# A graph layer's node phase and general path: bias as one 16-bit matmul, two phases folded into their neighbours

**Profiler page.** One profiled execution on the slowest core, in us unless ns is written; L12 is line 12 of the kernel. 1 busy time (PEld: TensorE's weight loads), 2 busy tenths in 40 slices (PEclk: granted clock), 3 DMA queues, 4 the chain that ended last, 5 costly groups with the idle time before them and its releaser, 6 DMA issues. The chain is left out here.

```text
span 3141.3 us, 52301 instructions
## 1 busy us (share of the span) xinstructions
PE 2320.9 (74%) x16353; PEld 1731.3 (55%) x16353; DVE 1947.9 (62%) x4244; ACT 926.8 (30%) x1591; POOL 2096.6 (67%) x2094
## 2 busy tenths in 40 slices
PE   2788753888888888888885996477766677666773
PEld 1444442655655565555653765466655566555663
DVE  7887787988888888888852227323344433444335
ACT  1433302333333333333320112132233222332222
POOL 0134361777777777777776777577777777777774
PEclk7999956899999999999996996588888888888887
DMA  7512411111111111111115220311222222222221
GB/s 200 176 40 74 51 41 19 35 39 36 32 41 34 37 31 41 37 37 30 38 30 130 61 61 10 63 32 35 44 39 40 38 40 44 39 40 39 44 40 42
DMA packets 193505, 155.55 MB, mean 50 GB/s; under 512 B 95679, under 2 KB 167740, under 8 KB 193231
## 3 DMA queue, kind: packets, MB, share of 16 engines
q1 hardware_dynamic: 116399, 102.27, 12.8%
q0 software_dynamic: 67776, 43.36, 8.3%
q10 hardware_dynamic: 9216, 8.58, 0.9%
HBM read 121.90 MB, written 40.21 MB: 52 GB/s over the span
## 5 line engine op out<-in xcount | busy, mean ns | idle before, releaser
L1003 POOL DMA_INDIRECT router_src_sorted<-edge_src,edge_place x768 | 858.6, 1118 | 268.8 <-issue 247.7
L1609 POOL DMA_INDIRECT gather_rows<-router_table,gather_index x800 | 781.3, 977 | 244.6 <-issue 243.5
L1212 PE MATMUL ps_sums<-x_parts,counts 128*128 128x512 f16 x2450 | 632.4, 398 | 1.7 <-DVE sums L1115 1.7
L1640 PE MATMUL ps_hidden<-x1n_cols,w_sb 128*128 128x256 f32 (+1 forms) x1600 | 402.5, 417 | 298.0 <-ACT hidden L1676 292.0
L1640 PEld LDWEIGHTS ps_hidden<-x1n_cols,w_sb 128*128 128x128 f32 x1600 | 336.0, 215 | 360.7 <-ACT hidden L1676 301.0
L1163 ACT CAST counts<-ps_counts 128x800 f16<-128x800 f32 x400 | 329.3, 825 | 508.1 <-PE ps_counts L1200 502.2
L1212 PEld LDWEIGHTS ps_sums<-x_parts,counts 128*128 128x128 f16 x2450 | 313.9, 142 | 153.7 <-issue 32.4
L1727 DVE TENSOR_TENSOR slot_scores<-node_rows,slot_mask 128x328 f32<-128x328 f32 (+1 forms) x25 | 12.5, 498 | 590.0 <-DMA node_rows<-router_rows_sorted,router_starts 589.9
L1200 PE MATMUL ps_counts<-high_onehot,low_onehot 128*128 128x100 bf16 x3200 | 225.7, 217 | 180.6 <-DVE high_onehot L62 177.4
L1655 PE MATMUL ps_expert_out<-w_sb,hidden 128*128 128x256 f32 x1568 | 356.7, 381 | 0.0
L1655 PEld LDWEIGHTS ps_expert_out<-w_sb,hidden 128*128 128x128 f32 x1568 | 299.4, 191 | 50.7
(11 more groups left out here) (295 smaller groups left out, 3696.0 us busy)
## 6 DMA issues: line engine op xcount, KB each, us to landing
dst_low_spread<-router_dst_low SPq DMA_DIRECT2D x128, 256.0 KB
gather_rows<-router_table,gather_index POOLq DMA_INDIRECT x800
router_src_sorted<-edge_src,edge_place POOLq DMA_INDIRECT x768
router_rows_sorted<-gather_rows SPq DMA_DIRECT2D x50, 160.0 KB, 1.8
neighbour_sum<-sums SPq DMA_DIRECT2D x50, 128.0 KB, 2.8
xn_table<-x_rows SPq DMA_DIRECT2D x7, 896.0 KB
x_rows<-x_padded ACTq DMA_DIRECT2D x7, 896.0 KB
neigh_rows<-neighbour_sum SPq DMA_DIRECT2D x49, 128.0 KB
```

The lines of the kernel that those rows point to most:

```text
L1003: nc.gpsimd.indirect_dma_start(SL, bass.IndirectOffsetOnAxis(ap=at_, axis=0), what, None, bounds_check=CHUNKS * ROWS - 1, oob_is_err=False ...
L1212: mm = nc.tensor.matmul(pm[:, j, :], at[:, q, :, j * HB + k], xhl[:, k, :], start=k == 0, stop=k == NB - 1)
L1609: nc.gpsimd.indirect_dma_start(row_buf[:, q, j, :], None, TAB, bass.IndirectOffsetOnAxis(ap=ix[:, c, j:j + 1], axis=0)).then_inc(got[q], 16)
L1640: mm = nc.tensor.matmul(phid[:, g % 4, (t % 2) * W * P:(t % 2) * W * P + n], w1s[:, k, t // FT, (t % FT) * P:(t % FT + 1) * P], XT[:, k, m ...
```

**Timings so far.**

| what | value |
|---|---|
| median of three runs | 3154.16 us |
| the profiled execution's own time | 3143.06 us |
| its span | 3141.3 us |
| PE busy | 2320.9 us, 74% |
| DVE busy | 1947.9 us, 62% |
| ACT busy | 926.8 us, 30% |
| POOL busy | 2096.6 us, 67% |
| node phase, first and last scatter start | 1668.1 us, 2005.7 us |
| chain that ended last, largest share | POOL, gather_rows L1609, 25% |

**Task.**

```python
# node phase: SAGE layer plus a linear attention's output, both with a bias
neigh_mean = segment_sum(xn[src], dst) / maximum(deg, 1)[:, None]
out = relu(concatenate([xn, neigh_mean], -1) @ W + b)          # b: gnn_b
x1 = x + out / maximum(norm(out), 1e-12) + (mix(xn) + b_out)   # b_out

# router: attention over 131072 random edges and one loop of each node
h = (layernorm(x1) @ W_gat).reshape(M, 4, 4)
e = leaky_relu(a_src[src] + a_dst[dst], 0.2)
ee = exp(e - segment_max(e, dst)[dst])
agg = segment_sum(h[src] * ee / denom[dst], dst) + b_gat
# then layernorm, top 2 of 4 experts, two matmuls with gelu between, weighted sum
```

**Patch.** The shift's work is handed to the `max` pass and the own term's work to the `soft` pass, inside the pass's own branches, and the two phases they had are gone. `edge_pass` gets the functions and calls them at the end of its branches; `first` runs ahead of VectorE's branch. In the node phase the two biases are loaded to three rows (0, 32 and 64 of 65), split by VectorE into three bf16 parts, and added by one bf16 matmul with 65 rows instead of one fp32 matmul with one row.

```diff
-        def edge_pass(kind):
+        def edge_pass(kind, rest=None):
...
+                then_sync, then_vector, then_scalar, first = rest(st) if rest else (None,) * 4
                 block = phase(st)
...
                         sp.wait_ge(s["scat"], 16 * tiles)
+                        if then_sync:
+                            then_sync(sp)
...
                 def _(dve):
+                    if first:
+                        first(dve)
                     with where(dve, flag):
...
-            bias = sb(st, "bias_row", [1, 2 * D])
+            bf = sb(st, "bias_rows_f", [65, 2 * D])
+            bh = sb(st, "bias_part", [65, 2 * D], BF16)
+            bias = sb(st, "bias_rows", [65, 2 * D], BF16)
+            oneb = sb(st, "bias_ones", [65, P], BF16)
...
-                for to, fr in ((wg[:, :, :], gnn_w.rearrange("(j p) d -> p j d", p=P)), (bias[0:1, 0:D], gnn_b.unsqueeze(0)),
-                               (bias[0:1, D:2 * D], b_out.unsqueeze(0))):
+                sp.wait_ge(s["bz"], 1)
+                for to, fr in ((wg[:, :, :], gnn_w.rearrange("(j p) d -> p j d", p=P)), *((bf[32 * k:32 * k + 1, c * D:(c + 1) * D], fr.unsqueeze(0)) for k in range(3) for c, fr in ((0, gnn_b), (1, b_out)))):
                     sp.dma_start(to, fr).then_inc(s["w_in"], 16)
...
-                pe.wait_ge(s["w_in"], 48)
+                pe.wait_ge(s["w_in"], 16 * 7)
+                pe.wait_ge(s["bch"], 10)
...
-                    nc.tensor.matmul(pg[:, q, :], ones[0:1, :], bias[0:1, :], start=True, stop=True, skip_group_check=True)
+                    nc.tensor.matmul(pg[:, q, :], oneb[:, :], bias[:, :], start=True, stop=True, skip_group_check=True)
...
             def _(dve):
                 TT, TS = nc.vector.tensor_tensor, nc.vector.tensor_scalar
+                nc.vector.memset(bf[:, :], 0.0).then_inc(s["bz"], 1)
+                bl = chain(dve, s["bch"], 0, None)
+                bl(nc.vector.memset(bias[:, :], 0.0))
+                bl(nc.vector.memset(oneb[:, :], 1.0))
+                dve.wait_ge(s["w_in"], 16 * 7)
+                for k in range(3):
+                    bl(nc.vector.tensor_copy(bh[:, :], bf[:, :]))
+                    bl(nc.vector.tensor_copy(bias[32 * k:32 * k + 1, :], bh[32 * k:32 * k + 1, :]))
+                    if k < 2:
+                        bl(TT(bf[:, :], bf[:, :], bh[:, :], ALU.subtract))
                 dve.wait_ge(s["deg_in"], 16)
...
-        edge_pass("max")
-        with ExitStack() as st:
+        def shift_of_max(st):
             ms = sb(st, "score_max", [P, NB, 2 * GH])
...
-            block = phase(st)
...
-        edge_pass("soft")
-        with ExitStack() as st:
+        def own_term(st):
             own = sb(st, "own_scores", [P, NB, 2, GH])
...
-            block = phase(st)
...
+            def first(dve):
                 nc.vector.memset(ag[:, :, :], 0.0).then_inc(ag_z, 1)
                 dve.wait_ge(ag_z, 1)
...
+        edge_pass("max", shift_of_max)
+        edge_pass("soft", own_term)
```

More of the change, by code:

```diff
@@ L788, in _ @@
                             assert k[0] == L
+                        if then_vector:
+                            then_vector(dve)
                 @block.scalar
@@ L796, in _ @@
                                 nc.scalar.activation(pay[:, GW:PAY], wts[:, 1, :], ACT.Exp).then_inc(s["exp_ok"], 1)
+                        if then_scalar:
+                            then_scalar(act)
                 @block.tensor
@@ L1285, in build @@
             nin = [sem("node_in0"), sem("node_in1")]
-            names = ["w_in", "x_in", "deg_in", "deg", "mean", "nt_ps", "nt_ok", "g_ok", "r_ok", "u_ok", "sq", "ss", "nrm", "inv", "x1", "bn", "mv",
+            names = ["bz", "bch", "w_in", "x_in", "deg_in", "deg", "mean", "nt_ps", "nt_ok", "g_ok", "r_ok", "u_ok", "sq", "ss", "nrm", "inv", "x1", "bn", "mv",
                      "var", "std", "rstd", "xn", "xt_ps", "xt_ok", "h_ps", "h_ok", "att", "tab_out"]
@@ L1480, in build, with sync, vector @@
-        edge_pass("soft")
-        W = 2
-        with ExitStack() as st:
+            def sync(sp):
+                sp.dma_start(MXS[:, :, :], by_block(MAXT)).then_inc(m_in, 16)
+                sp.wait_ge(m_ch, 6)
+                sp.dma_start(by_block(MD), ms[:, :, :]).then_inc(m_out, 16)
+                sp.wait_ge(m_out, 16)
+            def vector(dve):
+                dve.wait_ge(m_in, 16)
+                link = chain(dve, m_ch, 0, 6)
+                link(nc.vector.tensor_tensor(MXS[:, :, :], MXS[:, :, :], T[:, :, GW:PAY], ALU.max))
+                link(nc.vector.tensor_tensor(MXS[:, :, :], MXS[:, :, :], AD[:, :, :], ALU.add))
+                link(nc.vector.tensor_scalar(m2[:, :, :], MXS[:, :, :], SLOPE, None, ALU.mult))
+                link(nc.vector.tensor_tensor(MXS[:, :, :], MXS[:, :, :], m2[:, :, :], ALU.max))
+                link(nc.vector.tensor_copy(ms[:, :, 0:GH], AD[:, :, :]))
+                link(nc.vector.tensor_copy(ms[:, :, GH:2 * GH], MXS[:, :, :]))
@@ L1484, in build @@
+            return sync, vector, None, None
+        def own_term(st):
             own = sb(st, "own_scores", [P, NB, 2, GH])
             ag_z, ag_in, o_ch, o_z, o_e = sem("general_zero"), sem("general_in"), sem("own_chain"), sem("own_z"), sem("own_exp")
-            block = phase(st)
[L1488 to L1502, removed]
+            def sync(sp):
+                sp.wait_ge(ag_z, 1)
+                sp.dma_start(ag[:, :, :], by_block(AGG)).then_inc(ag_in, 16)
+                sp.wait_ge(ag_in, 16)
+            def scalar(act):
+                act.wait_ge(o_z, 1)
+                nc.scalar.activation(own[:, :, 0, :], own[:, :, 1, :], ACT.Exp).then_inc(o_e, 1)
@@ L1503, in _, with vector @@
+            def first(dve):
                 nc.vector.memset(ag[:, :, :], 0.0).then_inc(ag_z, 1)
                 dve.wait_ge(ag_z, 1)
[L1505 to L1517, removed]
+            def vector(dve):
+                TT = nc.vector.tensor_tensor
+                link = chain(dve, o_ch, 0, 6)
+                link(TT(own[:, :, 0, :], T[:, :, GW:PAY], AD[:, :, :], ALU.add))
+                link(nc.vector.tensor_scalar(own[:, :, 1, :], own[:, :, 0, :], SLOPE, None, ALU.mult))
+                link(TT(own[:, :, 0, :], own[:, :, 0, :], own[:, :, 1, :], ALU.max))
+                TT(own[:, :, 1, :], own[:, :, 0, :], MXS[:, :, :], ALU.subtract).then_inc(o_z, 1)
+                dve.wait_ge(o_e, 1)
+                dve.wait_ge(ag_in, 16)
+                link(TT(ag[:, :, GW:PAY], ag[:, :, GW:PAY], own[:, :, 0, :], ALU.add))
+                hs_ = T[:, :, 0:GW].rearrange("p b (h e) -> p b h e", e=NE)
+                link(TT(hs_, hs_, own[:, :, 0, :].unsqueeze(3).to_broadcast([P, NB, GH, NE]), ALU.mult))
+                link(TT(ag[:, :, 0:GW], ag[:, :, 0:GW], T[:, :, 0:GW], ALU.add))
@@ L1520, in build @@
+            return sync, vector, scalar, first
+        edge_pass("max", shift_of_max)
+        edge_pass("soft", own_term)
+        W = 2
         PAIRS = (NB + W - 1) // W
```

**Effect.** Run time stayed within half a per cent, down by 0.25%.

| | before | after |
|---|---|---|
| median | 3155.28 us (17 runs, 3144.84 to 3160.57) | 3147.32 us (17 runs, 3135.75 to 3150.08) |
| after / before | | 0.9975, 95% interval 0.9965 to 0.9984 |
| profiled execution's own time | 3143.06 us | 3145.99 us |
| its span | 3141.3 us | 3143.9 us |
| PE busy | 2320.9 us | 2278.4 us |

The change made the kernel 0.25% faster, about 7.9 us, with 5 to 11 us in the interval. The prediction of 3149.6 us was 2.3 us too high, with a gain of 4.6 us; its range held the time. The outcome, faster by over 0.2%, is the one to which it gave a chance of 0.34; it had held a change within 0.2% for likelier (0.60).

The account below looks back on a forecast made before the run. The prediction took GpSimd's scatters to set the node phase's end and its gathers the pace afterwards. From 3154.2 us it took 4.1 us for two phases and 0.5 us for the earlier store: 3149.6 us, 8 in 10 between 3142 and 3156.

Parts of the forecast that it names:

- TensorE's chain is shorter, and that is hidden: Node phase: one bf16 bias pass per block saves TensorE about 45 us, less some 4 us; GpSimd's scatters keep their end.
- The tail behind the last scatter is fixed, so the store's move is worth 0.5 us: Node phase's end: drain ends 10.2 us after the last scatter's start regardless; storing about 40 us earlier gains about 0.5 us.
- up to 5 us more might come off: Node phase's end: if the tail is not fixed, it may give up to 5 us more; hence the range's lower bound.
- Two phases are worth 4.1 us: Barriers after the node phase: four phases take 8.2 us, 2.05 us each; dropping two gives about 4 us, memset kept.
- The store among the scatters might slow them: Node phase: about nine scatters at 2.83 instead of 0.97 us add 17 us, kernel about 3166 us; called unlikely.

**Why the prediction held in its range, and which term of it was wrong.**

**The main cause.** The kernel gained 7.9 us (ratio 0.9975, 0.9965 to 0.9984). About 5.4 us of it come from the table store's traffic, which no longer runs while GpSimd's last scatters have to land; about 3 us come from the two dropped phases. (From the node phase's first scatter to the last phase's first gather the trace has 8.2 us less with both, 5.2 us less with the bias part alone, 3.0 us less with the two phases folded in alone.) Before, the wait for the scatters ended 7.5 us after the last one had started, 0.3 us behind the landing of the store (2013.2 and 2012.9 us). In the changed kernel, whose bf16 bias matmul lets the store go out 48.5 us earlier counted from the first scatter, it ended 2.1 us after. With the bias part alone it was 2.2 us, and the kernel took 0.9982 of before (0.9967 to 0.9997). With the store held back to the last three scatters, and all else as changed, it was 8.8 us, 0.2 us behind the store's landing.

**TensorE's chain is shorter, and that is hidden: right.** The prediction said that one bf16 pass for two fp32 ones takes about 45 us out of TensorE's chain, less 4 us for splitting the bias, and that the scatters keep the phase's end all the same. A block went from 4.33 to 3.26 us, 52 us over the loop; the first bias matmul came 31.9 us after the first scatter instead of 28.6 us; VectorE was done 285.2 us after it instead of 333.7 us. So the chain became 48.5 us shorter, somewhat more than forecast. The 256 scatters took 337.6 us before and 337.8 us after. With 32 of them left out, the kernel before came only 2.2 us sooner to its last phase, the changed one 33.8 us: it was the second chain, close behind, that had set the end in the one and had gone from the other.

**The tail behind the last scatter is fixed, so the store's move is worth 0.5 us: wrong, and the step that failed.** The prediction saw that GpSimd's drain ended 10.2 us after the last scatter's start in this phase and 10.1 us in the phase before, and took the sum of wait and drain for a constant. From it came the 0.5 us, for which no sum was given. The agreement was chance. The wait follows the store and the drain does not: with 256 scatters the drain was 2513 ns in every kernel, whether the wait was 2.1 or 8.8 us. Two sums that agree, of parts that differ (7.7 us up to the drain and 2.5 us of drain here, 2.7 us and 7.4 us there), are no evidence for a fixed total; the parts should have been explained one by one. In the changed kernel's own run of that earlier phase, with the same drain of 7395 ns, the sum was 12.4 us. The term was forecast at 0.5 us and measured at 5.4 us. The prediction's own remark that up to 5 us more might come off was the truer reading. That its sum still came within 2.3 us is in part luck: this term was 5 us too small, the one for the phases 1 us too large, and the kernel before had a median 1.1 us higher over 17 runs than over the three that the sum started from.

The Trainium skill, on its page "DMA: Bandwidth & Descriptors", section "Queues, rings and completion order", says that the write with which a DMA counts up its semaphore lands only after every earlier write from that DMA engine, across its queues. The traces agree: in three kernels with the store near the end (before, with the phases folded in alone, and with the store held back) the wait ended 0.2 to 0.3 us after the store's landing; in a fourth, the changed kernel with its last 32 scatters left out, where the store went out 9 us ahead of the last scatter, 1.0 us after. That is one part of the tail; that the packets themselves ran late is the other. Before, the last scatter's packets ran up to 4.7 us after its start instead of 1.7 us, and its wait ended another 2.8 us later instead of 0.4 us. In the changed kernel with 32 scatters left out, the packets ran as early as without a store (1.7 us), and the wait still ended 3.6 us behind them. The same section of the Trainium skill says that an engine takes turns between its queues packet by packet; the traces show that the store's packets and the scatters' share those 4.7 us, but not in what order an engine took them. The Trainium skill's page "Perfetto Trace Analysis", section "DMA Instruction — SWDGE (GPSIMD)", says that the end recorded for a DMA issued by GpSimd is that of writing the descriptors, not of moving the data. Here too: a scatter is 0.97 us long in the rows, its last packet ran 1.7 us after its start, and the wait for it ended no sooner than 2.1 us after its start.

**Two phases are worth 4.1 us: right in kind, too large.** The prediction divided 8.2 us between five barriers by four phases and took 2.05 us for each of the two dropped. It was 3.0 to 3.3 us for both. The mean of 2.05 us held a phase of 2.7 us with a memset of 0.88 us in it; that memset was kept. The two phases that left the row took 1.9 us and, without the memset, 1.8 us, and the two that stayed grew by 0.4 us together. With the phases folded in alone, the five barriers' 8.2 us became 4.9 us for three. That kernel's time, 0.9996 of before (0.9982 to 1.0011), cannot show 3 us for sure.

**The store among the scatters might slow them: it did not.** The longest scatter was 1.68 us after the change and 2.83 us before. From first start to last the scatters took 337.6 and 337.8 us. A pause of 3.0 us on GpSimd begins 0.9 us behind the store's landing in the changed kernel, but it is not the store's: the kernel before has it at the same place, after the 226th scatter, and another after the 113th.

**What stays open.** Why GpSimd pauses for 3 us after every 113th scatter, and why its drain then goes by the scatters behind the last pause (2.5 us for 30, 7.4 us for 90, 9.1 us for 111). The counts fit in all seven kernels, but only three of them occur, and no kernel was made to change them on purpose. Phases with 49 transfers of another kind had drains of 4.7 and 6.0 us, so the 82 to 84 ns hold for these scatters alone.

**What to carry to other kernels.**

When two chains end a phase together, shortening one gives only its distance to the other, but moving its last transfer away from the other's last transfers can give more than that: here 5.4 us, from a store of 490 KB that had landed among the final scatters. Read a phase's end part by part (last issue, landing, drain, barrier), since a total that looks the same in two phases may be made of different parts. An empty phase between two barriers cost 1.5 to 2.1 us here, mostly 1.8 us; a mean over phases with work in them overstates what an empty one gives back.

**What the runs showed of the hardware.**

- The wait for small scatters ended 0.2 to 0.3 us after the landing of a large store that was issued on another queue 2.7 to 3.9 us ahead of the last of them, which is 7.5 to 8.8 us after the last one's start; without the store, 2.1 to 2.2 us after it. Of the 5.4 us between the kernel before and the changed one, 3.0 us are packets that ran later and 2.4 us a longer time from the last packet to the end of the wait.
- GpSimd's drain at the end of a phase had the same length to the nanosecond in all kernels with the same number of scatters: 2513 ns after 256 (five kernels), 9128 ns after 224 (two kernels). The earlier phase with 768 had 7395 ns in all seven. Fewer scatters can give the longer drain: it goes by the number behind the last of the 3 us pauses, which come after every 113th scatter.
- The same code ahead of the first barrier took 405 to 417 us in the profiled executions, 405 in the kernel before and with the phases alone, 414 to 417 in the others. The granted TensorE clock of the first 200 us does not tell them apart: it was 0.90 both in the first of these and in the one with the bias part alone, which took 414.7 us. This spread of 12 us in one unchanged stretch is larger than the effect of the change.
